# Attention block: the residual sum is built in the output tensor by accumulating DMAs

### What does this kernel compute?

```python
g  = group_norm(x, G=32)                                   # per batch
xn = layernorm_over_channels(g) * gamma1 + beta1           # tokens x 512
q, k, v = split(xn @ w_qkv + b_qkv)                        # 8 heads
o  = softmax(q @ k.T / 8) @ v                              # per head
o  = layernorm(o) * gamma2 + beta2
out = x + ((o @ w_out + b_out) + xn)
```

### What does the change do?

SyncE now stores the normalised x (`gb`) straight into the output tensor. When that has landed, GpSimd issues four DMAs of 1 MB that add x (`xb`) to it in DRAM. In the output stage ScalarE takes each projected tile from PSUM with its bias (`take_projected`), and GpSimd issues for each a 256 KB DMA that adds it to the output (`add_y`). The scratch tensor, its loads, GpSimd's `add_x` arithmetic and VectorE's `residual` are gone. Ahead of an accumulating DMA GpSimd runs a one-element addition (`mark`). Cut to the core:

```diff
@@ SyncE
-                if u == LOAD_Z:
-                    ...
-                        load_z(b, 0, c)
...
                 for t in range(NT):
                     w = slice(t * W, (t + 1) * W)
-                    sp.wait_ge(z_ready, b * NT + t + 1)
-                    sp.dma_start(z_dram[bass.ds(b, 1), :, :, w]..., xb[:, :, w]).then_inc(z_out, 16)
+                    sp.wait_ge(norm_ready, b * NT + t + 1)
+                    sp.dma_start(out_v[bass.ds(b, 1), :, :, w]..., gb[:, :, w]).then_inc(z_out, 16)
...
-                for t in range(NT):
-                    for c in range(NK):
-                        store_y(t, c)
-                        if t + 1 < NT:
-                            sp.wait_ge(y_out[c], b * (16 * NT) + 16 * (t + 1))
-                            load_z(b, t + 1, c)
@@ GpSimd
-            def add_x(b, t):
-                w = slice(t * W, (t + 1) * W)
-                pool.wait_ge(norm_ready, b * NT + t + 1)
-                nc.gpsimd.tensor_tensor(xb[:, :, w], xb[:, :, w], gb[:, :, w], ALU.add).then_inc(z_ready, 1)
+            def mark(done):
+                pool.wait_ge(marked, done)
+                nc.gpsimd.tensor_tensor(marker[:, :], zero[:, :], zero[:, :], ALU.add).then_inc(marked, 1)
+
+            def add_x(b):
+                pool.wait_ge(z_out, (b + 1) * (16 * NT))
+                mark(b * MARKS)
+                for t in range(NT):
+                    w = slice(t * W, (t + 1) * W)
+                    nc.gpsimd.dma_start(out_v[bass.ds(b, 1), :, :, w]..., xb[:, :, w],
+                                        accum_op=ALU.add).then_inc(x_added, 16)
+
+            def add_y(b, n):
+                t, c = divmod(n, NK)
+                pool.wait_ge(y_ready, b * (NT * NK) + n + 1)
+                mark(b * MARKS + (n + 1))
+                nc.gpsimd.dma_start(out_v[bass.ds(b, 1), :, c, t * W:(t + 1) * W]..., y_st[:, c, :],
+                                    accum_op=ALU.add).then_inc(y_out[c], 16)
...
-                add_x(b, 0)
-                sum_squares(b, 0, 3)
-                for t in range(1, NT):
-                    add_x(b, t)
+                sum_squares(b, 0, 3, b * MARKS)
+                add_x(b)
+                pool.wait_ge(marked, b * MARKS + 1)
                 for s in range(2):
                     if s == 0:
-                        pool.wait_ge(z_ready, (b + 1) * NT)
                         pool.wait_ge(xl_ready, (b + 1) * NT)
                     else:
-                        pool.wait_ge(z_out, (b + 1) * (16 * NT))
+                        pool.wait_ge(x_added, (b + 1) * (16 * NT))
...
+                for n in range(NT * NK):
+                    if not final and n == 14:
+                        sum_squares(b, 1, 0, b * MARKS + (n + 1))
+                    add_y(b, n)
                 if not final:
-                    for t in range(3):
-                        sum_squares(b, 1, t)
+                    for t in (1, 2):
+                        sum_squares(b, 1, t, (b + 1) * MARKS)
@@ ScalarE
+            def take_projected(b, t, c):
+                n = t * NK + c
+                act.wait_ge(po_ready, b * (NT * NK) + n + 1)
+                act.wait_ge(y_out[c], b * (16 * NT) + 16 * t)
+                nc.scalar.activation(y_st[:, c, :], ps[:, BANK_OUT[n % 2], :], ACT.Identity,
+                                     bias=bias_y[:, c:c + 1]).then_inc(y_ready, 1)
...
                 for t in range(NT):
-                    act.wait_ge(z_ready, b * NT + t + 1)
+                    act.wait_ge(z_out, (b + 1) * (16 * NT))
                     act.wait_ge(xl_ready, b * NT + t + 1)
                     qk_halves(b * HEADS, 0, t, b * (HEADS * UNITS), bank=t)
+                for c in range(NK):
+                    act.wait_ge(y_out[c], b * (16 * NT))
...
                         output_hi(b, t, k)
-                if not final:
-                    norm_first(b, 1)
+                        take_projected(b, t - 1, k)
+                if final:
+                    for c in range(NK):
+                        take_projected(b, 3, c)
+                else:
+                    take_projected(b, 3, 0)
+                    squares(b, 1, 0)
+                    take_projected(b, 3, 1)
+                    squares(b, 1, 1)
+                    take_projected(b, 3, 2)
+                    layer_std(b, 1, 0)
+                    squares(b, 1, 2)
+                    take_projected(b, 3, 3)
+                    layer_std(b, 1, 1)
@@ VectorE
-            def residual(b, t, c):
-                ...
-                nc.vector.scalar_tensor_tensor(out=z_st[:, c, :], in0=ps[:, BANK_OUT[n % 2], :], scalar=bias_y[:, c:c + 1],
-                                               in1=z_st[:, c, :], op0=ALU.add, op1=ALU.add).then_inc(y_ready, 1)
...
-                    dve.wait_ge(z_ready, b * NT + t + 1)
```

More of the change, by code:

```diff
@@ L64 @@
 BANK_FOLD = {u: BANK_PROJ if u in (21, 29) else BANK_MX[0] for u in FOLD}
-LOAD_OB, LOAD_WO, LOAD_Z = {6: 0, 8: 1, 13: 2, 15: 3}, {16: 0, 21: 1}, 14
+LOAD_OB, LOAD_WO = {6: 0, 8: 1, 13: 2, 15: 3}, {16: 0, 21: 1}
 OUT_EARLY = 1
@@ L93 @@
 SLOT_MX = 4 * KB
+MARKS = 1 + NT * NK
 BATCH_MX = SLOT_MX * HEADS
@@ L143, in program @@
     wo_v = w_out.rearrange("(k p) n -> p k n", p=P)
-    z_dram = nc.dram_tensor("z_scratch", (BATCH, P, NK, T), F32, kind="Internal").ap()
     w_dram = nc.dram_tensor("w_scratch", (2, P, NK, 3 * C), F32, kind="Internal").ap()
@@ L195, in program @@
         carrier = sb("carrier", [P, 1])
+        marker = sb("marker", [P, 1])
         ident = sb("ident", [P, P])
@@ L219, in program @@
         wo_l = w_halves[:, :, :, :].rearrange("p a k c -> p a (k c)")
-        z_st = vt[:, :].rearrange("p (k w) -> p k w", w=W)
+        y_st = vt[:, :].rearrange("p (k w) -> p k w", w=W)
         ps = ctx.enter_context(nc.psum_tensor("ps", [P, 8, W], F32))
@@ L235, in program @@
         norm_ready, xh_ready, xl_ready = sem("norm_ready"), sem("xh_ready"), sem("xl_ready")
-        z_ready, z_out, rows_set = sem("z_ready"), sem("z_out"), sem("rows_set")
+        z_out, x_added, marked, rows_set = sem("z_out"), sem("x_added"), sem("marked"), sem("rows_set")
         w_in, w_hi, w_lo, w_out = [sem(f"w_in{k}") for k in range(NK)], sem("w_hi"), sem("w_lo"), sem("w_out")
@@ L260, in program @@
         po_ready, y_ready = sem("po_ready"), sem("y_ready")
-        z_in = [sem(f"z_in{i}") for i in range(4)]
         y_out = [sem(f"y_out{i}") for i in range(4)]
@@ L334, in beside_last @@
                                  ).then_inc(ob_in[t], 16)
-                if u == LOAD_Z:
-                    sp.wait_ge(turn_full, slot.h * NT + NT)
-                    sp.wait_ge(z_out, b * (16 * NT) + 16 * NT)
-                    for c in range(NK):
-                        load_z(b, 0, c)
-            def load_z(b, t, c):
-                sp.dma_start(z_st[:, c, :],
-                             z_dram[bass.ds(b, 1), :, c, t * W:(t + 1) * W].rearrange("o p t -> (o p) t")).then_inc(z_in[c], 16)
             def load_x(b, ahead):
@@ L393, in batch @@
                     w = slice(t * W, (t + 1) * W)
-                    sp.wait_ge(z_ready, b * NT + t + 1)
-                    sp.dma_start(z_dram[bass.ds(b, 1), :, :, w].rearrange("o p k t -> (o p) k t"), xb[:, :, w]).then_inc(z_out, 16)
+                    sp.wait_ge(norm_ready, b * NT + t + 1)
+                    sp.dma_start(out_v[bass.ds(b, 1), :, :, w].rearrange("o p k t -> (o p) k t"), gb[:, :, w]).then_inc(z_out, 16)
                 for t in range(NT):
@@ L460, in unit, with sum_squares @@
                     add_halves(slot, TAKE[u - 1])
-            def sum_squares(b, ahead, t):
+            def sum_squares(b, ahead, t, marks):
                 pool.wait_ge(sq_ready, b * NT + (ahead * NT + t + 1))
+                if marks is not None:
+                    pool.wait_ge(marked, marks)
                 q = sq[t % 2]
@@ L468, in sum_squares @@
                 nc.gpsimd.tensor_tensor(q[:, 0, :], q[:, 0, :], q[:, 1, :], ALU.add).then_inc(sq_sum, 1)
-            def add_x(b, t):
-                w = slice(t * W, (t + 1) * W)
-                pool.wait_ge(norm_ready, b * NT + t + 1)
-                nc.gpsimd.tensor_tensor(xb[:, :, w], xb[:, :, w], gb[:, :, w], ALU.add).then_inc(z_ready, 1)
+            def mark(done):
[6 more added lines that the diff above has]
+                    w = slice(t * W, (t + 1) * W)
+                    nc.gpsimd.dma_start(out_v[bass.ds(b, 1), :, :, w].rearrange("o p k t -> (o p) k t"), xb[:, :, w],
+                                        accum_op=ALU.add).then_inc(x_added, 16)
[3 more added lines that the diff above has]
+                mark(b * MARKS + (n + 1))
+                nc.gpsimd.dma_start(out_v[bass.ds(b, 1), :, c, t * W:(t + 1) * W].rearrange("o p t -> (o p) t"), y_st[:, c, :],
+                                    accum_op=ALU.add).then_inc(y_out[c], 16)
             for k in range(NK):
@@ L478, in _ @@
             for t in range(3):
-                sum_squares(0, 0, t)
```

(34 more changed lines are left out.)

### What did one profiled run look like?

One profiled execution on the slowest core, in us unless ns is written; L12 is line 12 of the kernel. 1 busy time (PEld: TensorE's weight loads), 2 busy tenths in 40 slices (PEclk: granted clock), 3 DMA queues, 4 the chain that ended last, 5 costly groups with the idle time before them and its releaser, 6 DMA issues.

```text
span 3781.2 us, 60021 instructions
## 1 busy us (share of the span) xinstructions
PE 3527.8 (93%) x15968; PEld 2783.9 (74%) x15968; DVE 3245.9 (86%) x4413; ACT 2586.0 (68%) x3802; POOL 2815.8 (74%) x1228
## 2 busy tenths in 40 slices
PE   3999999998799999999879999999987999999997
PEld 1778888876578788887657878788765788888766
DVE  5888888898788888889878898988988888898995
ACT  2577777776367777777636777777753777777784
POOL 5588888886368888889446788888835788888892
PEclk8999999998899999999989999999998999999999
DMA  5322222223322222222332222222223222222222
GB/s 212 74 49 55 48 51 50 48 51 111 122 64 51 55 49 51 50 51 49 121 120 54 49 55 48 57 51 50 73 101 108 52 51 57 49 57 48 48 81 80
DMA packets 336237, 255.59 MB, mean 68 GB/s; under 512 B 227600, under 2 KB 252176, under 8 KB 332816
## 3 DMA queue, kind: packets, MB, share of 16 engines
q1 hardware_dynamic: 335888, 251.55, 26.4%
HBM read 86.02 MB, written 56.62 MB: 38 GB/s over the span
## 4 chain that ended last, share of the span: by engine, by line
PE 63%; DVE 12%; issue 12%; POOL 7%; ACT 2%; DMA 2%; SPq 0%; DVEq 0%; POOLq 0%; ACTq 0%
PE ps L1024 12%; PE ps L1043 9%; PE ps L1082 9%; PE ps L1083 8%; PE ps L1101 8%; PE ps L1102 8%; POOL pl L458 6%; DVE nm L711 3%; PE ps L1052 2%; DVE ps L728 2%; PE ps L1053 1%; PE ps L1219 1%; PE ps L1198 1%; PE ps L1200 1%; PE ps L1199 1%
## 5 line engine op out<-in xcount | busy, mean ns | idle before, releaser
L458 POOL TENSOR_TENSOR pl<-probs,ph 128x1024 fp32r<-128x1024 f32 x1024 | 2450.2, 2404 | 574.9 <-ACT ph L573 570.2
L711 DVE TENSOR_REDUCE nm<-ps 128x1 f32<-128x1024 f32 x1024 | 1246.9, 1219 | 253.1 <-PE ps L1043 250.1
L569 ACT ACTIVATE probs<-ps 128x512 f32<-128x512 f32 x2048 | 1108.7, 593 | 461.2 <-PE ps L1102 432.5
L573 ACT ACTIVATE ph<-probs 128x1024 fp32r<-128x1024 f32 x1024 | 1086.5, 1061 | 286.1 <-PE ps L1083 275.6
L1082 PE MATMUL ps<-ph,v_hl 128*128 128x512 f32 x2048 | 820.0, 400 | 36.3 <-POOL pl L458 20.9
L1101 PE MATMUL ps<-q_hh,k_hl 128*128 128x512 f32 x2048 | 808.6, 395 | 11.9 <-ACT probs L569 7.7
L1102 PE MATMUL ps<-q_lm,k_h 128*128 128x512 f32 x2048 | 805.1, 393 | 0.0
L1083 PE MATMUL ps<-pl,v_hl 128*128 128x512 f32 x2048 | 804.1, 393 | 0.0
L1043 PE MATMUL ps<-k_hl,q_hh 128*128 128x512 f32 x2048 | 666.7, 407 | 21.6 <-DVE nm L711 15.3
L732 DVE TENSOR_TENSOR ps<-ps,probs 128x512 f32<-128x512 f32 x896 | 626.8, 700 | 48.8 <-DVE ps L728 1.6
L728 DVE TENSOR_TENSOR ps<-ps,probs 128x512 f32<-128x512 f32 x896 | 620.2, 692 | 5.1 <-issue 2.2
(11 more groups left out here) (106 smaller groups left out, 3008.5 us busy)
## 6 DMA issues: line engine op xcount, KB each, us to landing
q_hh<-rs SPq DMA_DIRECT2D x224, 128.0 KB, 2.4
k_hl<-rs SPq DMA_DIRECT2D x224, 128.0 KB, 2.4
xb<-in_x_dram SPq DMA_DIRECT2D x16, 1024.0 KB, 8.3
w_halves<-w_scratch SPq DMA_DIRECT2D x128, 128.0 KB, 2.7
z_scratch<-xb SPq DMA_DIRECT2D x16, 1024.0 KB, 4.6
vt<-z_scratch SPq DMA_DIRECT2D x64, 256.0 KB, 3.1
out_dram<-vt SPq DMA_DIRECT2D x64, 256.0 KB, 3.1
ot_low<-ot SPq DMA_DIRECT2D x124, 128.0 KB, 2.2
```

What stands on the lines that cost most here:

```text
L458: nc.gpsimd.tensor_tensor(pl[:, u % 2, :], probs[:, u % 2, :], ph[:, u % 2, :], ALU.subtract).then_inc(pl_ready, 1)
L569: e = nc.scalar.activation(probs[:, u % 2, i * W:(i + 1) * W], ps[:, BANK_S[(2 * u + i + 64 * s) % 3], :], ACT.Exp, scale=SCALE).then_inc( ...
L573: nc.scalar.activation(ph[:, u % 2, :], probs[:, u % 2, :], ACT.Copy).then_inc(ph_ready, 1)
L711: nc.vector.tensor_reduce(nm4[:, q % 2, i, kc // 2:kc // 2 + 1], scores, op=ALU.max, axis=AX.X, negate=True).then_inc(mx_free, 1)
```

### How fast was the old version?

| | |
|---|---|
| median of 3 runs | 3780.72 us |
| profiled execution, its own time | 3783.05 us |
| its span in the profile | 3781.2 us |
| TensorE busy | 3527.8 us (93%) |
| VectorE busy | 3245.9 us (86%) |
| GpSimd busy | 2815.8 us (74%) |
| ScalarE busy | 2586.0 us (68%) |
| DMA queues' share of 16 engines | 26.4% + 0.4% |
| chain that ended last | PE 63%, DVE 12%, issue 12%, POOL 7% |

### What was expected?

It took TensorE's projections to bound the output stage. 18 us from the first three output stages, 4 from the last and 8 from four prologues (net 2 each) sum to 30 us, giving 3751 us, range 3722 to 3805 us.

### Faster or slower?

New time over old: 1.0046, so close to no change.

The changed kernel takes 3797.61 us (median of 5 runs) against 3781.27 us (median of 5 runs of the kernel before): ratio 1.0046, 95% interval 1.0035 to 1.0056. It is slower by about 17 us. The profiled executions differ by less, 3791.6 against 3781.2 us of span, so the traces account for 10.4 us of it.

What follows compares the result with a forecast made beforehand.

Steps and rivals of the forecast that it cites:

- nearly hidden, costing 2 us: Prologue: first units wait for the four accumulating DMAs of x, some 25 us in flight, costing 2 us each prologue.
- the way to a slower kernel: Prologues: accumulating DMAs at a third of the assumed pace, first units some 25 us later, about 3850 us; slower 0.28.
- Output stages: First three batches' output stages: ScalarE takes the tiles, 6 of TensorE's 7.9 us waits back in each, 18 us.
- The 4 us of the last stage: Last output stage: without loads 3.2 instead of 3.8 us a tile, 6 us, less 2 for a slower last DMA.
- Low parts without GpSimd's additions: Prologue: VectorE's 16 low parts, 1276 ns each beside GpSimd's additions, each get 0.5 us faster, 8 us per prologue.
- The sum of squares behind the last tile: Prologue: GpSimd's second-quarter sum stands behind the last add_y, so one sum and DMA issues come late, 4 us back.

### Why was the prediction wrong?

The prediction forecast 3751 us, 30 us faster; the kernel became 17 us slower. The measured time lies inside its range of 3722 to 3805 us, on the other side of the kernel before.

**The main cause: four 1 MB DMAs per batch that GpSimd issues in the prologue to add x to the output.** With them alone left out, the kernel took 3753.1 us, ratio 0.9936 to the kernel before, against 1.0046 for the change: they cost 1.1%, about 42 us, 10 us in each of four prologues. The step that failed is the prediction's term for this wait: it put the four at 25 us of flight, "nearly hidden, costing 2 us" a prologue. The flight time was off by a quarter only: in one prologue they were issued from 1971.36 us on and had landed by 2002.7 us, 31 us later. What failed is "nearly hidden", so that its 2 us a prologue are 10:

- The prediction counted only the constant rows that GpSimd writes into the K and Q tiles, and the first unit behind them. It left out that the duplicates of K and Q, SyncE's 128 KB copies of each projected quarter, travel at the same time. They land in 8.7 and 9.7 us instead of 2.2 and 2.3, and the last one stands in TensorE's way for about 9 us (27.7 us in three of the four prologues). The row maxima begin 33.8 us after the first projection; without the DMAs of x, 24.2 us. In the third prologue the last duplicate flew 9.4 us instead of 2.3, and SyncE's slower issues had sent it off 2.6 us later.
- There was hardly any slack behind it. GpSimd's second pair of these rows, which waits for the SBUF of x, did not hold the first unit in the change, but it ended only 1.9 us before that unit started. With the DMAs held until the duplicates had landed, the duplicates were fast again, but the first unit slipped by 15.5 us after the maxima and the kernel took 3821.46 us. So freeing the duplicates by holding the large DMAs only makes the other wait the one that counts.
- Adding doubles the median flight of one of these DMAs, 20.7 us against 10.1 stored plainly. With plain stores the kernel takes 3782.96 us, ratio 1.0015, so the adding is 12 of the 42 us. The prediction had named only a three times slower pace as the way to a slower kernel. The pace it assumed was already enough: the plain stores had all landed 18 to 19 us after the first issue, sooner than its 25 us, and still cost 30 us in four prologues.

That a small DMA of one queue is slowed by a large one of another agrees with the Trainium skill, DMA: Bandwidth & Descriptors, section Queues, rings and completion order, which says that each DMA engine takes turns between queues and drains a whole packet before it switches. The trace shows the 2.3 to 9.7 us, but not the turns themselves.

**Output stages: right, the last one with some luck.** It expected 6 us back in each of the first three and 4 us in the last; the trace shows 6.5 us (75.0 to 68.5) and 3.8 us (57.3 to 53.5). TensorE's waits for VectorE to free a bank, 7.9 us in one stage, are gone. The 4 us of the last stage were 6 us for the pace less 2 us for a slower last DMA. The pace gave 3.8 us and the DMA cost nothing, for from the last matmul to the end it is 7.9 us before and 7.8 us after: two terms were off by 2 us each and cancelled.

**Low parts without GpSimd's additions: a gain, but too large and for another reason.** The low parts are VectorE's split of the normalised x. The prediction expected 8 us per prologue, 16 x 0.5 us, as if each of the 16 operations were slowed beside GpSimd's additions. Their mean did fall from 1276 to 742 ns, 19.4 to 10.8 us of VectorE time. But 14 of the 16 had taken 0.74 us before as well; the other two had stood for the length of an addition, 4.99 and 5.10 us. The first of them came before the first projection, where its going was worth 3.9 us (35.4 us from one batch's last projection of the output to the next batch's first projection with the additions, 31.5 without, both with the late sum of squares); the second came when TensorE already had work, and about 2 us were won there (26.4 and 24.2 us to the row maxima), some 6 us in all. In the very first prologue the first projection came 5.6 us sooner. A part of the saving may have gone to the clock, which no run isolated: in the kernel before, TensorE stood 1.8 us of the second 5 us of its projections waiting for a low part, after the change it stood not at all; but it ran their first 5 us at a granted clock of 0.50 (1.2 of 2.4 GHz) where the kernel before had 0.58, after 10 us in which it had been busy for 5.6 and 2.5 us. That the additions hold VectorE up agrees with the Trainium skill, SBUF — State Buffer, section SBUF: two separate sides, which says that GpSimd and a VectorE operation with two SBUF inputs share a pair of ports, and that the one that starts first keeps it for its whole instruction. The trace agrees: both long operations began 0.5 us after an addition of 5 us and ended 0.55 us after it, while VectorE's operations on the normalised x with one input in PSUM took 0.73 to 0.75 us beside others of these additions.

**The sum of squares behind the last tile: right, somewhat small.** GpSimd's sum of squares of the second quarter, which the next batch's normalisation needs, now waits behind the last projected tile's DMA; for that the prediction took 4 us off its gain in each prologue. The order costs only where a batch follows another, three times. With this one sum moved ahead of the last tile's DMA the ratio fell from 1.0046 to 1.0005, 15 us or 5 us each. GpSimd's last accumulating DMA waits for ScalarE, which takes the last tile only after the squares of the third quarter, so a sum that was ready at 1922 us began at 1933 us.

In sum, by ratios: the change costs 17 us, of which 42 are the DMAs of x and 15 the late sum, against a gain of about 40 that the same subtraction leaves for the rest (17 = 42 + 15 - 40). A kernel without both was not run. The traces show where that gain lies: 23 us in the four output stages and some 26 us at the low parts (5.6 + 3 x 3.9 + 4 x 2.2). Against it stand 3 x 3.3 us before the first projection of a batch, which remain when only the projected tiles are added by DMAs and the sum is early (30.9 us against 27.6); what holds them stays open. The output part of the change alone, with the sum ahead of the last tile's DMA, took 3768.43 us, ratio 0.9974.

### What carries over to other kernels?

Before a large DMA is put on a second queue, list the small DMAs that other engines wait for in the same stretch, and give each the large one's presence as a cost; here 4 MB in flight made a 2.3 us copy take 9.7 us. An operation that becomes a DMA keeps its source busy for the whole flight, so look at who wants that memory next. When an in-order engine is given new instructions that wait, look at what stands behind them: one sum placed after such a wait was worth 15 us.

### What did the hardware show that was not expected?

- An accumulating DMA of 1 MB, four in flight, landed in 20.7 us in the median, GpSimd's plain one in 10.1 us. With the duplicates out of the way the accumulating one landed in 16.4 us. At 256 KB, issued a tile apart, an accumulating DMA landed in 4.7 us, where SyncE's plain store of that size in the kernel before took 3.1 us.
- SyncE's own issue of a 128 KB DMA took 2.30 and 2.62 us while these were in flight, against 0.5 to 0.6 us for every issue of that kind in the run without them.
- Two of 16 equal VectorE operations took 5 us instead of 0.74, the two that met an addition of GpSimd already under way. A mean of 1276 ns over the group did not show it; the shortest, median and longest did.
- It also goes the other way: the one-element addition ahead of the DMAs of x took 3.59 us in the third prologue, where it started among VectorE's low parts and ended when they did; most took 0.2 us.
